# A fused attention and expert layer: weights turned inside the first turns, constants earlier, and another order around the gather

**Trace summary.** How to read it: one execution, slowest core, us unless ns; L and a number is a source line. 1 busy time by engine, 2 the same in 40 slices (tenths; PEclk the granted TensorE clock), 3 DMA queues, 4 the chain that set the end, 5 groups by cost and what they waited for, 6 DMA issues and landing times.

```text
span 1277.1 us, 47369 instructions
## 1 busy us (share of the span) xinstructions
PE 1183.8 (93%) x18940; PEld 1046.9 (82%) x18940; DVE 1076.4 (84%) x4298; ACT 697.3 (55%) x2410; POOL 332.3 (26%) x149
## 2 busy tenths in 40 slices
PE   5676999999999999999999999999999999999866
PEld 3565888888888888888888888888888888888855
DVE  1445899999998998989999989899999999988963
ACT  3255666555556665555566655555666655556310
POOL 1222123333321223333212233332122333321210
PEclk9887999999999999999999999999999999999978
DMA  7004456456544455465445554554445555544462
GB/s 201 6 6 107 109 134 143 107 116 143 143 115 110 133 143 117 105 143 144 115 118 124 143 125 97 143 143 118 118 121 143 133 93 139 143 122 116 126 145 51
DMA packets 300322, 153.32 MB, mean 120 GB/s; under 512 B 278111, under 2 KB 291271, under 8 KB 291911
## 3 DMA queue, kind: packets, MB, share of 16 engines
q1 hardware_dynamic: 300103, 150.29, 48.4%
HBM read 78.44 MB, written 4.72 MB: 65 GB/s over the span
## 4 chain that ended last, share of the span: by engine, by line
PE 88%; DVE 6%; issue 3%; ACT 2%; DMA 0%; SPq 0%; POOL 0%; DVEq 0%; ACTq 0%
PE bank L999 17%; PE bank L842 13%; PE bank L829 12%; PE bank L879 9%; PE bank L852 9%; PE bank L949 5%; PE bank L887 3%; PE bank L920 3%; PE bank L867 3%; PE bank L898 3%; PE bank L930 3%; PE bank L986 2%; PE bank L970 2%; PE bank L917 2%; PE bank L966 2%
## 5 line engine op out<-in xcount | busy, mean ns | idle before, releaser
L342 POOL TENSOR_TENSOR rstd<-veps,minus_half 128x1 f32<-128x1 f32 x32 | 69.7, 2179 | 767.3 <-DVE veps L745 767.3
L999 PE MATMUL bank<-ue,coef 128*128 128x256 f32 x1024 | 226.5, 379 | 1.0 <-ACT coef L402 1.0
L999 PEld LDWEIGHTS bank<-ue,coef 128*128 128x128 f32 x1024 | 192.1, 190 | 26.1 <-ACT coef L402 1.4
L842 PE MATMUL bank<-uc,hot_r 128*128 128x32 bf16 x6144 | 161.2, 177 | 33.1 <-issue 32.9
L842 PEld LDWEIGHTS bank<-uc,hot_r 128*128 128x128 bf16 x6144 | 157.8, 96 | 39.1 <-issue 38.9
L438 ACT ACTIVATE P<-bank,smax 128x64 f32<-128x64 f32 x512 | 151.8, 349 | 55.2 <-DVE smax L608 55.2
L829 PEld LDWEIGHTS bank<-z,hot_rT 128*128 128x128 bf16 x2048 | 155.2, 96 | 28.5 <-issue 27.1
L829 PE MATMUL bank<-z,hot_rT 128*128 128x32 bf16 x2048 | 161.5, 177 | 6.7 <-DVE picked L580 5.3
L829 PE MATMUL bank<-zl,hot_rT 128*128 128x32 bf16 x2048 | 160.7, 177 | 0.0
L829 PE MATMUL bank<-zll,hot_rT 128*128 128x32 bf16 x2048 | 160.7, 177 | 0.0
L829 PEld LDWEIGHTS bank<-zl,hot_rT 128*128 128x128 bf16 x2048 | 155.7, 96 | 0.0
(11 more groups left out here) (141 smaller groups left out, 2343.7 us busy)
## 6 DMA issues: line engine op xcount, KB each, us to landing
hot_rT<-expert_rows SPq DMA_DIRECT2D x64, 1024.0 KB, 6.5
xt<-in_x SPq DMA_DIRECT2D x32, 128.0 KB, 2.4
out<-x1k SPq DMA_DIRECT2D x32, 128.0 KB, 2.1
ue<-in_L_ffn_up_embed SPq DMA_DIRECT2D x1, 2048.0 KB, 16.3
ct<-in_ctx SPq DMA_DIRECT2D x32, 32.0 KB, 2.1
z<-in_L_ffn_W_up SPq DMA_DIRECT2D x1, 1024.0 KB, 10.0
expert_rows<-r_h SPq DMA_DIRECT2D x64, 8.0 KB, 1.8
hot_r<-hot_rT SPq DMA_TRANSPOSE x64, 7.0
```

Source lines behind the costliest of these rows:

```text
L342: nc.gpsimd.tensor_tensor(rstd[:, :], veps[:, :], minus_half[:, :], ALU.pow).then_inc(S["rstd_ok"], 1)
L842: last = mm(bG[k % 2][:, 32 * (q - 16 * k):32 * (q - 16 * k) + 32], hot_r[:, q, :], uc[:, n, q, :], start=(n == 0), stop=(n == 2))
L999: last = mm(bG0[:, 0:DM], coef[:, c, :, :].rearrange("r h q -> r (h q)"), ue[:, c, :], start=(c == 0), stop=(c == C - 1))
```

**Timings so far.**

| | before |
|---|---|
| time, median of 3 runs | 1275.04 us (1273.11 to 1277.86) |
| time of the profiled execution / its span | 1278.87 us / 1277.1 us |
| TensorE busy | 1183.8 us (93%) |
| VectorE busy | 1076.4 us (84%) |
| ScalarE busy | 697.3 us (55%) |
| GpSimd busy | 332.3 us (26%) |
| TensorE busy from 400 to 760 us / from 760 to 1120 us | 353.16 us / 353.40 us of 360 |
| VectorE busy in the same two stretches | 329.00 us / 329.44 us of 360 |
| granted TensorE clock, mean / from 60 to 80 us / from 400 to 1120 us | 0.972 / 0.77 / 1.00 |
| TensorE idle ahead of the scatter's products | 33.1 us in all |
| chain that ended last, share of TensorE | 88% |

**Computes.**

```python
def xattn(q, latent_kv, Wq, Wkv_expand, Wout):           # 16 heads of 16
    qp = q @ Wq.T
    k, v = jnp.split(latent_kv @ Wkv_expand.T, 2, axis=-1)
    ...                                                  # heads
    scores = jnp.einsum('bhqd,bhkd->bhqk', qh, kh) * inv_sqrt_d
    scores = jnp.where(causal, scores, jnp.finfo(scores.dtype).min)
    out = jnp.einsum('bhqk,bhkd->bhqd', jax.nn.softmax(scores, axis=-1), vh)
    ...
    return out @ Wout.T

def ffn(x, W_up, b_up, W_down, b_down, W_q, keys, down_embed, up_embed):
    h = silu(jnp.einsum('btd,cd->btc', x, W_up) + b_up)
    h = jnp.einsum('btc,pc->btp', h, W_down) + b_down
    q = jnp.einsum('btp,rp->btr', h, W_q)
    ...
    sim = jnp.einsum('pbthn,hkpn->pbthk', q, keys)
    scores, idx = lax.top_k(sim, 8)
    ...                                                  # 64 sums per head, the best 8, their experts
    z = jnp.einsum('btd,bthkd->bthk', h, down_embed[indices])
    z = silu(z * jax.nn.softmax(sc, axis=-1))
    return jnp.einsum('bthk,bthkd->btd', z, up_embed[indices])

x = x + jnp.tanh(g_xattn[0]) * xattn(layernorm(x), ctx_512, ...)
x = x + jnp.tanh(g_ffn[0]) * ffn(layernorm(x), ...)
```

**Modification.** The weights that were transposed between turns 1 and 2 are now transposed inside turn 1 (W_out, W_up, W_down, the down embedding) and turn 2 (the keys and simW), through two PSUM banks, with the copies shared out between VectorE and ScalarE. The order of their loads follows. GpSimd makes all constants ahead of turn 1. Turns without Ct have another order: the bias of the dense part moves to other banks, so that the scores need not wait for it, and VectorE decodes after the maxima (`decode` is the old code of stage B as a function). In full turns VectorE does both parts of the silu ahead of the first picked products and sums these ahead of the maxima; ScalarE does the tanh zt ahead of hT. The context and the weights W_kv lie doubled on the partitions, so that the two value products use one half of the array's rows each and write a bank each; the seed is made of four products of 64 rows and 64 columns.

```diff
-        WkvT = sb("WkvT", [CTX, 2 * DM])
...
+        WkvT = sb("WkvT", [2 * CTX, 2 * DM])
...
-        ct = sb("ct", [128, 2, CTX])
+        ct = sb("ct", [128, 2, 2, CTX])
...
-        ctxT = sb("ctxT", [CTX, 2, 2, SEQ])
+        ctxT = sb("ctxT", [2 * CTX, 2, 2, SEQ])
...
+        up_pre_fill = coef[:, :, :, :].rearrange("r c h q -> r (c h q)")[:, 0:DUP].rearrange("p (a t) -> p a t", a=8)
...
+        WQ, WKV, WO, WUP, WDN, DE, KEYS = 0, 1, 2, range(3, 7), range(7, 9), range(9, 13), range(13, 15)
+        BY_ACT = [WKV, *DE, *KEYS]
+
+        def weights_bank(n):
+
+            return bG[n % 2]
+
+        def copy_weights(eng, n):
+
+            _, _, srcs, dst, scale = groups[n]
+            eng.wait_ge(S["wT_pe"], n + 1)
+            rows, w = srcs[0].shape[1], srcs[0].shape[0]
+            src = weights_bank(n)[0:rows, :].rearrange("p (a w) -> p a w", w=128)[:, 0:len(srcs), 0:w]
+            if n in BY_ACT:
+                nc.scalar.activation(dst, src, ACT.Copy, scale=scale).then_inc(S["wT_act"], 1)
+            elif scale == 1.0:
+                nc.vector.tensor_copy(dst, src).then_inc(S["wT_dve"], 1)
+            else:
+                nc.vector.tensor_scalar(dst, src, scale, None, ALU.mult).then_inc(S["wT_dve"], 1)
...
-                    sp.dma_start(ct[:, ls, :], ctx_d[L.t:L.t + 1, :, :].rearrange("a p d -> p (a d)")).then_inc(S[f"ctx_in{ls}"], 16)
+                    sp.dma_start(ct[:, ls, :, :], ctx_d[L.t:L.t + 1, :, :].rearrange("a p d -> p a d").to_broadcast([128, 2, CTX])).then_inc(S[f"ctx_in{ls}"], 16)
...
 
             sp.dma_start(wq_n, Wq.rearrange("(a p) k -> p a k", p=128)).then_inc(S["wq_in"], 16)
             start(sp, turn, 0)
-            sp.dma_start(wkv_n, Wkv.rearrange("(a p) k -> p a k", p=128)).then_inc(S["wkvo_in"], 16)
+            for rows in range(2):
+                sp.dma_start(wkv_n[:, :, rows, :], Wkv.rearrange("(a p) k -> p a k", p=128)).then_inc(S["wkv_in"], 16)
+            sp.dma_start(wo_n, Wout.rearrange("(a p) k -> p a k", p=128)).then_inc(S["wo_in"], 16)
+            sp.dma_start(wup_n, W_up.rearrange("(a p) k -> p a k", p=128)).then_inc(S["wup_in"], 16)
+            start(sp, turn, 1)
+            sp.dma_start(gates[:, 0:1], g_xattn.rearrange("(a b) -> a b", b=1).to_broadcast([128, 1])).then_inc(S["small_in"], 16)
+            sp.dma_start(gates[:, 1:2], g_ffn.rearrange("(a b) -> a b", b=1).to_broadcast([128, 1])).then_inc(S["small_in"], 16)
             sp.dma_start(bup_sb[:, :], b_up.rearrange("(a p) -> p a", p=128), allow_slow_non_contiguous=True).then_inc(S["small_in"], 16)
             sp.dma_start(bdn_sb[:, :], b_down.rearrange("(p a) -> p a", a=1)).then_inc(S["small_in"], 16)
-            sp.dma_start(gates[:, 0:1], g_xattn.rearrange("(a b) -> a b", b=1).to_broadcast([128, 1])).then_inc(S["small_in"], 16)
-            sp.dma_start(gates[:, 1:2], g_ffn.rearrange("(a b) -> a b", b=1).to_broadcast([128, 1])).then_inc(S["small_in"], 16)
-            sp.dma_start(wo_n, Wout.rearrange("(a p) k -> p a k", p=128)).then_inc(S["wkvo_in"], 16)
-            start(sp, turn, 1)
+            sp.dma_start(wdn_n, W_down).then_inc(S["wdn_in"], 16)
+            sp.dma_start(de_n, down_embed.rearrange("(c r) d -> r c d", r=R)).then_inc(S["de_in"], 16)
             for s in range(2):
                 sp.dma_start(wr_n[s * 64:s * 64 + 64, :, :],
                              W_r[s * 512:s * 512 + 512, :].rearrange("(h n) p -> n h p", n=64)).then_inc(S["router_in"], 16)
-            sp.dma_start(wup_n, W_up.rearrange("(a p) k -> p a k", p=128)).then_inc(S["wup_in"], 16)
-            sp.dma_start(wdn_n, W_down).then_inc(S["wdn_in"], 16)
             sp.dma_start(keys_n[0:NK, :, :].rearrange("k h (s n) -> k h s n", s=2),
                          keys.rearrange("h k s n -> k h s n")).then_inc(S["router_in"], 16)
-            sp.dma_start(de_n, down_embed.rearrange("(c r) d -> r c d", r=R)).then_inc(S["de_in"], 16)
             sp.dma_start(ue[:, :, :], up_embed.rearrange("(c r) d -> r c d", r=R)).then_inc(S["ue_in"], 16)
...
             nc.gpsimd.tensor_copy(ident_h[:, :], ident[:, :]).then_inc(S["consts"], 1)
-            start(pool, turn, 1)
             step(nc.gpsimd.memset(uc[:, :, :, :], 0.0))
             step(nc.gpsimd.iota(col_iota[:, :], pattern=[[1, C]], base=0, channel_multiplier=0, **small))
             step(nc.gpsimd.iota(a_iota[:, :, :], pattern=[[1, K8], [0, 2 * SLOTS]], base=0, channel_multiplier=0, **small))
             nc.gpsimd.iota(p_iota[:, :], pattern=[[0, 1]], base=0, channel_multiplier=1, **small).then_inc(S["consts"], 1)
-            pool.wait_ge(S["simw_done"], 1)
+            start(pool, turn, 1)
             pipeline(pool, turn)
...
                 def values(odd):
                     rows = slice(odd * 64, odd * 64 + 64)
                     A.wait("v_pe")
                     A.free("rT_pe")
-                    copy(v_diag[rows, :, :, odd, :],
-                         bP0[rows, :].rearrange("k (b h o d) -> k b h o d", b=2, h=8, o=2)[:, :, :, odd, :], f"v_sb{odd}")
+                    for s in range(2):
+                        last = nc.scalar.activation(v_diag[rows, s, :, odd, :],
+                                                    bP[s][rows, 0:DM].rearrange("k (h o d) -> k h o d", h=8, o=2)[:, :, odd, :], ACT.Copy)
+                    last.then_inc(S[f"v_sb{odd}"], 1)
...
-                    if Fw:
+                    if Fw and Ct:
...
-                if Fw:
+                if Fw and Ct:
                     up_bias(0)
                     up_tanh(0)
-                if B:
+                if B and Ct:
                     B.wait("dif_ok")
                     B.free("p_ok")
                     nc.scalar.activation(ex[:, :, :], dif[:, :, :], ACT.Exp).then_inc(S["ex_ok"], 1)
...
+                    if not Fw:
+                        act.wait_ge(S["consts"], 1)
                     for h in range(4):
                         last = nc.scalar.activation(k_diag[:, :, :, h, :], bD[:, 256:512].rearrange("p (a b k) -> p a b k", a=2, b=2),
                                                     ACT.Copy, scale=head_of[:, h:h + 1])
                     last.then_inc(S["kdiag"], 1)
-                if Fw:
+                if Fw and not Ct:
+                    up_bias(0)
+                    up_tanh(0)
+                if Fw and Ct:
                     up_bias(1)
                     up_tanh(1)
...
                 if A:
                     exps(0)
+                if Fw and not Ct:
+                    up_bias(1)
+                    up_tanh(1)
+                if A:
                     exps(1)
+                if B and not Ct:
+                    B.wait("dif_ok")
+                    B.free("p_ok")
+                    nc.scalar.activation(ex[:, :, :], dif[:, :, :], ACT.Exp).then_inc(S["ex_ok"], 1)
+                if Ct:
+                    Ct.wait("zp_ok")
+                    nc.scalar.activation(zt[:, :], zp[:, :], ACT.Tanh, scale=0.5).then_inc(S["zt_ok"], 1)
                 if Fw:
                     Fw.wait("hid_pe")
                     Fw.free("z_pe3")
                     nc.scalar.activation(hT[:, :], bD[:, 0:TILE], ACT.Identity, bias=bdn_sb[:, 0:1]).then_inc(S["hid_sb"], 1)
-                if Ct:
-                    Ct.wait("zp_ok")
-                    nc.scalar.activation(zt[:, :], zp[:, :], ACT.Tanh, scale=0.5).then_inc(S["zt_ok"], 1)
                 if A:
                     probs_T(0)
                     probs_T(1)
                     A.wait("rinv_ok")
                     A.free("rT_pe")
                     copy(r_wide[:, :, :], rinv[:, :].unsqueeze(2).to_broadcast([128, HEADS, HD]), "rw_ok")
+                if Fw and Fw.t == 0:
+                    for n in KEYS:
+                        copy_weights(act, n)
...
                     copy(rT[:, :, :], bD[:, 256:512].rearrange("d (a q) -> d a q", a=2), "rT_sb")
+                if A and not Fw:
+                    for n in DE:
+                        copy_weights(act, n)
...
-            move_weights(act, 1, ATTENTION)
+            copy_weights(act, WKV)
             start(act, turn, 1)
-            move_weights(act, 1, OTHERS)
-            act.wait_ge(S["simw_done"], 1)
...
+                if B and Ct:
+                    decode(B)
+                if Fw and not Ct:
                     up_silu(0)
+                    if A:
+                        scores_max(0)
+                        scores_max(1)
+                    up_silu(1)
+                if B and not Ct:
+                    decode(B)
+                if Fw and Ct:
+                    up_silu(0)
+                    up_silu(1)
                 if Ct:
                     gathered(0)
-                if Fw:
-                    up_silu(1)
-                if A:
+                    gathered_sum(0)
+                if A and (Ct or not Fw):
                     scores_max(0)
                     scores_max(1)
                 if Ct:
                     gathered(1)
-                    gathered_sum(0)
```

(167 more changed lines are left out.)

93 lines of the change are left out of this document (50 added, 43 removed).

**Forecast.** TensorE was taken to set the pace, busy some 98% from 400 to 1120 us, with VectorE nearly as full. 1275 less 21 (full turns) less 15 (fill) gives 1239 us, range 1225 to 1254.

**Outcome.** Change in run time: -3.3%.

The changed kernel takes 1233.04 us (median of 4 runs, 1229.85 to 1235.25), against 1274.13 us of the kernel before in the same session: a ratio of 0.967, 95% interval 0.964 to 0.970.

The account below looks back on a forecast made before the run.

Parts of the forecast that it names:

- The first turns: Filling of the pipeline, turns 1 to 3: gains less the costs of weight copies and key products, net 15 us saved.
- The block of weights between turn 1 and turn 2: Weights and key products between 43.5 and 56.2 us go into other idle time of the first turns: 12 us saved.
- The memset beside VectorE's normalisation: First turn: 7.5 us wait for xn lies beside GpSimd's 5.2 us memset; with the memset ahead, some 5 us go.
- The earlier start: Start of the kernel: starting without Wout gives about 2 us.
- Weight copies in turn 1: Cost in the fill: copies of weights delay rinv and xn2T by about 3 us.
- The key products in turn 2: Cost in the fill: key products put about 5 us into turn 2.
- The new order of turns 2 and 3: Fill: the new order in turns 2 and 3 gives back about 4 us of the key products' cost.
- The full turns: Steady turns: new products and new order save net about 0.75 us a turn, over 28 turns 21 us.
- the value products on two halves of the array: Full turns, TensorE: two value products taking 1.1 us in a row run side by side, about 0.5 us less.
- the seed in quarters: Full turns, TensorE: the seed made in quarters should save 0.2 us of 0.6.
- the one on VectorE's order: Full turns: new order fills about half of VectorE's 0.87 us idle before picked products, moving the scatter's products forward.
- The feared hole: Full turns: hT behind the tanh opens a hole ahead of the dense products, +0.3 us; chance of slower overall 0.02.

**Why the prediction was right, and which of its steps were not.**

**The outcome.** The change saved 41.1 us (1274.13 to 1233.04 us, forecast 1239 with a range of 1225 to 1254). Its main cause is the filling of the pipeline: with the full turns put back to the old products and the old order, and the first turns left as changed, the kernel still took 1247.18 us against 1274.74 of the kernel before in that session, 27.6 us less. Undoing the full turns cost the other 14.1 us (1233.04 to 1247.18, measured in two sessions, so that the parts add up to 41.7). The forecast had these shares at 15 and 21 us. The total came out within 6 us partly by luck: the first turns brought far more than forecast and, by this run, the full turns less.

**The first turns: the term was mis-sized, 15 us forecast, 27.6 measured.** Turns 1 to 4 end at 165.3 us in the trace before and at 136.4 us after.
- The block of weights between turn 1 and turn 2 was put at 12 us, and that was right: it stood from 43.56 to 56.24 us, 12.7 us, and in the changed kernel turn 2 starts with no gap. With the block put back in the changed kernel it took 11.8 us and the kernel 1242.44 us, 9.4 us more (in the traces turns 1 to 4 end 12.5 us later).
- The memset beside VectorE's normalisation (the instruction that writes xn) was put at 5 us, and that was right. With the constants late again turn 1 ended 5.0 us later, the kernel took 1237.39 us, 4.4 us more (in the traces turns 1 to 4 end 6.2 us later), and xn took 5.28 us instead of 0.41. The Trainium skill, page "SBUF — State Buffer", section "SBUF: two separate sides", says that a GpSimd operation and a VectorE operation in a two-port mode cannot share a pair of ports: whichever starts first holds it for its whole instruction, and the other is blocked. That run's trace agrees: xn started 0.08 us behind a memset of 5.21 us and ended 0.15 us after it; in which mode xn ran, no run shows.
- The earlier start was put at 2 us and is 4.95 us: the first transposes of xn start at 7.65 us instead of 12.60. Before, TensorE stood still for W_out until 9.9 us; now it waits for W_kv until 5.8 us. No run undid this alone; the sizes are those of the two traces.
- The step that failed here: the sum has no term for TensorE's clock, and keeping TensorE at work made products that were left as they were run faster. In turn 1 the W_out product took 2.07 us before, 1.13 us in the changed kernel and 2.07 us again with the weights outside, where the granted clock from 28 to 36 us was 0.50 (1.2 GHz) against 1.00 (2.4 GHz); in that run turn 1 ended 2.3 us later. Turn 2 gained more: with the constants late TensorE stood idle for 5.23 us just before it, the granted clock from 36 to 40 us was 0.50, and the same turn 2 took 33.5 us instead of 30.3.
- Two costs were set against the gains. Weight copies in turn 1, put at 3 us, are nearly absent: VectorE's reciprocal of the softmax sums, behind most of them, starts at 22.56 us, and at 22.71 us in the run without them, and the last transposes of turn 1 wait 0.78 us for a copy. The key products in turn 2, put at 5 us, cost about 3.9 us: 33.8 us with them and 29.8 us without, in two runs whose turn 2 begins at the lower clock. The new order of turns 2 and 3, put at 4 us, is in the same manner about 2.4 us in turn 2 (32.2 us before, 29.8 us with the weights outside) and 1.2 us in turn 3. These sizes are estimates from pairs of traces.

**The full turns: 0.75 us a turn forecast, 0.75 us measured between the shortest turns (36.24 to 35.49 us), but the way there was told wrongly.** The forecast names 0.7 us for the products, about 0.4 and 0.5 us for two waits of VectorE that are filled, and an unnamed part that comes back; how this makes 0.75 it does not say.
- The sizes of the products were right: the value products on two halves of the array went from 1.13 to 0.70 us (0.5 us forecast), the seed in quarters from 0.59 to 0.41 (0.2 us forecast). The Trainium skill, page "TensorE: Matmul & The Clock Gate", Part 3, says that small products in different tiles of the array run at the same time; the trace agrees, with four passes in 0.70 us where they took 1.13.
- The step that failed is the one on VectorE's order: filling half of the 0.87 us ahead of the picked products was to move the scatter forward. With the products in a row and the tanh behind hT, but VectorE's new order kept, the shortest turn was 36.23 us, the same as with the old order (36.24). The idle time only moved: VectorE now waits up to 1.0 us for the second tanh of the silu. With the tanh zt put ahead of hT as well, the turn fell to 35.66 us, and the kernel from 1251.03 to 1235.93 us. Whether the tanh would do the same with VectorE's old order was not run.
- Why the tanh is worth that: in ScalarE's old order, zt of one tile stood behind hT of a later tile, and hT waits for that tile's dense product on TensorE. So the chain to the coefficients uc, and with it the scatter, hung on a product it does not use. zp, the operand of zt, was ready 0.65 us before zt could start, and TensorE stood idle 0.42 us at the scatter.
- The gains do not add. The products alone make the shortest turn 0.47 us shorter (36.24 to 35.77), the tanh alone 0.57 us (36.23 to 35.66), both 0.75 us. The waits show what limits each. With the new products and the old order, VectorE still waited for the tanh (12.5 us from 200 to 1130 us, 13.8 before) and TensorE at the scatter (11.9 us, 12.7 before): the shorter products bring this chain forward and do not break it. With the tanh ahead the wait at the scatter is mostly gone (4.6 us), and the shorter products then give only 0.17 us more, while TensorE now waits 0.35 us a turn for VectorE's picked products (9.2 us in that stretch, none with the products in a row). Undoing the products alone cost 2.9 us and the order alone 2.3 us, within what the runs scatter, and undoing both 14.1 us.
- "28 turns of 0.75 us" is 21 us. In the changed kernel's trace the mean turn gained 0.60 us, 16.7 us in all: many turns are longer than the shortest, up to 37.22 us, and in the longest TensorE stands idle in the scatter (0.86 us once) with nothing in the profile that it waits for. In the traces of the two runs with the same full turns (the constants late, the weights outside) the mean gained about 0.75 us, 21 us in all. So a single execution says no more than that this term lies between some 14 and 21 us.
- The feared hole, hT waiting for the tanh, did not open: TensorE's weight loads waited 5.7 us for hT from 200 to 1130 us before and 4.2 us after.

**What stays open.** The irregular long turns have no cause in the profile, and they vary between executions: the mean lies above the shortest turn by 0.32 and 0.34 us in two traces with the new order, by 0.18 and 0.19 us in two others, by 0.15 us with VectorE's part of it alone, and by 0.17, 0.09 and 0.08 us in the three with the old order. Whether the new order makes them likelier is not shown. Of the 27.6 us of the first turns, 9.4 and 4.4 us were isolated by runs; the earlier start and the new order of turns 2 and 3 rest on traces alone. The two runs with a shortest turn of 36.23 and 36.24 us differ by 3.9 us in time, most of it in turns 2 to 4. In turn 2, whose code is the same in both, the granted clock from 32 to 36 us was 0.68 in the slower and 1.00 in the faster, and the turn took 32.3 and 30.4 us; what set it off, and the difference in turn 4, are open.

**What to carry to other kernels.**

Where an engine's fixed order puts an operation of one tile behind an operation of another tile that waits for a third engine, the two tiles are chained though no data joins them; look for an operand that is ready well before its consumer starts, with the blocker on the same engine just ahead. Two changes to the same loop are not to be added, since the second may only uncover the next wait: undo both together before judging either by undoing it alone. In the filling of a pipeline, price a block of preparation by the idle time it can hide in, and read from the trace at which clock the products beside it run: here filling TensorE's idle time brought a W_out product from 2.07 to 1.13 us. When a gain of some us is read from one trace, look first at how much the untouched turns differ between executions, 4 us here.

**What the runs showed of the hardware.**

A GpSimd memset of 5.21 us held a VectorE instruction on other tensors for 5.28 us, thirteen times its 0.41 us. In the first 28 us the profile gives a granted clock of 1.00 for the kernel before, while its W_kv products take 1.19 us there and 0.71 us later for the same shape, so durations, not that row, tell the level at the start. Transposes alone brought TensorE to its faster durations: in the kernel before, TensorE had stood idle for 7.51 us, then did two transposes, and from 43.99 us on nothing but float32 transposes of weights: the first 24 took a median of 421 ns each, the next 24, of which 8 are smaller, a median of 272 ns. An idle stretch of 5.23 us ahead of turn 2 was followed by a granted clock of 0.50 from 36 to 40 us and a turn 3.3 us longer.
